# Cross-attention: the row maximum in two 16-bit parts, added by a second accumulating product, and query rows turned once

## What was changed

The first score product and the second now use the same turned queries, `QT`, kept for four batches. The maximum is written as two bf16 parts into columns of `m_parts` (16 columns for each half of the 128), turned by one transpose, copied to `mT`, and subtracted by a second product that accumulates onto each score product: its left side, `minus_rows`, has -1 in the rows of its head's parts and 0 elsewhere, equal in every column. `m_parts`, `mT` and `minus_rows` lie in the memory of `w_pairs`, which the first block has finished with, and GpSimd fills `minus_rows` and clears `m_parts` at the start of the stage.

```diff
--- before.py
+++ after.py
@@ -270,10 +270,13 @@
         frames = W2_raw[:].rearrange("p a b -> p (a b)")
         v_frame = frames[:, 0:2 * H * HC].rearrange("p (b c) -> p b c", b=2)
         outT = frames[:, 2 * H * HC:2 * H * HC + 2 * P]
-        QT, QmT, KT = QKT[:, 0:2], QKT[:, 2:4], QKT[:, 4:8]
+        QT, KT = QKT[:, 0:4], QKT[:, 4:8]
         m2 = sb("m2", [P, H])
-        m_neg = sb("m_neg", [P, H])
-        m_rest = sb("m_rest", [P, 1, H])
+        MR = 2 * HG
+        minus_rows = w_pairs[:, 0:HG * P].rearrange("p (g k) -> p g k", g=HG)
+        m_parts, mT = (w_pairs[:, (HG + n) * P:(HG + n + 2) * P].rearrange("p (b q) -> p b q", b=2) for n in (0, 2))
+        minus_part = sb("minus_part", [P, HR, HG])
+        minus_head = sb("minus_head", [P, HG])
         PT = W1_raw[:].rearrange("p (a h) q -> p a h q", a=2)
         sum2 = sb("sum2", [P, H])
         rsum2 = sb("rsum2", [P, H])
@@ -489,6 +492,10 @@
 
             return ap.rearrange("p (h d) -> p h d", h=H)
 
+        def max_part(b, part):
+
+            return m_parts[:, b].rearrange("p (r x) -> p r x", r=HR)[:, :, part:MR:2].rearrange("p r g -> p g r")
+
         def banks(a):
 
 
@@ -722,7 +729,14 @@
                 ch(pool.memset(QK[:, :, :, :, 6 * HD:HS], 0.0))
                 ch.settle()
                 ch(pool.memset(QK[:, :, 0, :, 6 * HD], 1.0))
-                pool.memset(QK[:, :, 1, :, 6 * HD + 1:6 * HD + 4], 1.0).then_inc(pads_ready, 1)
+                ch(pool.memset(m_parts, 0.0))
+                own = minus_ident[:].rearrange("p (r x) -> p r x", r=HR)
+                ch(pool.tensor_tensor(minus_part[:], own[:, :, 0:MR:2], own[:, :, 1:MR:2], ALU.add))
+                ch.settle()
+                ch(pool.tensor_tensor(minus_head[:], minus_part[:, 0], minus_part[:, 1], ALU.add))
+                ch.settle()
+                pool.tensor_tensor(minus_rows, bc(minus_head[:], P), ones[:].unsqueeze(1).broadcast_to((P, HG, P)),
+                                   ALU.mult).then_inc(pads_ready, 1)
 
             def prepare_frames():
 
@@ -1109,13 +1123,19 @@
                                             ident16[:])
                     last.then_inc(ready, 1)
 
-                def half_scores(a, left, right, used, ready):
-
+                def half_scores(a, left, right, ready, largest=None):
+
+                    used = 6 * HD + 1
                     for g in range(HG // 2):
                         for r in range(HR):
                             rows = slice(HS * r, HS * r + used)
                             last = pe.matmul(PS[:, 2 * a + r, g * P:(g + 1) * P], left[rows, HG // 2 * a + g, :],
-                                             right[rows, HG // 2 * a + g, :], start=True, stop=True)
+                                             right[rows, HG // 2 * a + g, :], start=True, stop=largest is None)
+                        if largest is not None:
+                            for r in range(HR):
+                                rows = slice(HS * r, HS * r + used)
+                                last = pe.matmul(PS[:, 2 * a + r, g * P:(g + 1) * P], minus_rows[rows, HG // 2 * a + g, :],
+                                                 largest[rows, :], start=False, stop=True)
                     last.then_inc(ready, 1)
 
                 def route_step(j):
@@ -1143,7 +1163,7 @@
                             pe.wait_ge(w_split, E)
                         after(pe, p_ready, 2 * (k - 5) + a + 1)
                         after(pe, max_done, 2 * (k - 3) + a + 1)
-                        half_scores(a, QT[:, i % 2], KT[:, i], 6 * HD + 1, score_psum)
+                        half_scores(a, QT[:, i], KT[:, i], score_psum)
                 l, i = divmod(j - 1, TB)
                 if there(-l):
 
@@ -1177,7 +1197,7 @@
                     after(pe, m_ready, k - 2)
                     after(pe, qT_ready, k - 1 if there(-((j - 3) // TB)) else B)
                     after(pe, qmT_ready, k - 3)
-                    spread(4, i, 0, qmT_psum)
+                    pe.transpose(PS[:, 4, 0:P // 2].bitcast(BF16), m_parts[:, i % 2, :], ident16[:]).then_inc(qmT_psum, 1)
                 l, i = divmod(j - 2, TB)
                 if there(-l):
 
@@ -1210,7 +1230,9 @@
 
                         after(pe, max_done, 2 * (k - 2) + a + 1 if there(-((j - 3) // TB)) else 2 * B)
                         after(pe, p_ready, 2 * (k - 5) + a + 1)
-                        half_scores(a, KT[:, i], QmT[:, i % 2], 6 * HD + 4, scoreT_psum)
+                        if u == 1 and j == 1:
+                            after(pe, pads_ready, 1)
+                        half_scores(a, KT[:, i], QT[:, i], scoreT_psum, mT[:, i % 2, :])
 
                 half_shifted(0)
                 route_step(j)
@@ -1549,8 +1571,7 @@
                 l, i = divmod(j - 4, TB)
                 if there(-l):
                     after(act, qmT_psum, k - 2)
-                    act.copy(QmT[:, i % 2].rearrange("p a d -> p (a d)"), PS[:, 4, :].bitcast(BF16)
-                             ).then_inc(qmT_ready, 1)
+                    act.copy(mT[:, i % 2, :], PS[:, 4, 0:P // 2].bitcast(BF16)).then_inc(qmT_ready, 1)
 
                 def half_exp(a):
                     l, i = divmod(j - 5, TB)
@@ -1563,8 +1584,8 @@
                 l, i = divmod(j - 2, TB)
                 if there(-l):
                     after(act, qT_psum, k)
-                    after(act, score_psum, 2 * (k - 2))
-                    act.copy(QT[:, i % 2].rearrange("p a d -> p (a d)"), PS[:, 4, :].bitcast(BF16)
+                    after(act, scoreT_psum, 2 * (k - 4))
+                    act.copy(QT[:, i].rearrange("p a d -> p (a d)"), PS[:, 4, :].bitcast(BF16)
                              ).then_inc(qT_ready, 1)
                 half_exp(1)
                 if route_turn(u) and j == 0:
@@ -2175,6 +2196,7 @@
                 def half_max(a):
 
                     if there(-((j - 3) // TB)):
+                        after(dve, m_ready, k - 2)
                         after(dve, score_psum, 2 * (k - 2) + a + 1)
                         dve.tensor_reduce(half_heads(m2[:], a), banks(a).rearrange("p r (g t) -> p r g t", t=P),
                                           AX.X, ALU.max).then_inc(max_done, 1)
@@ -2211,17 +2233,13 @@
 
 
                     after(dve, max_done, 2 * (k - 1))
-                    parts3 = QK[:, i, 0, :, 6 * HD + 1:6 * HD + 4]
-                    step(dve.tensor_scalar(m_neg[:], m2[:], -1.0, -0.1 * NEG, ALU.mult, ALU.min))
+                    after(dve, qmT_psum, k - 3)
+                    m = m2[:].rearrange("p (g r) -> p g r", r=HR)
+                    high = max_part(i % 2, 0)
+                    step(dve.tensor_scalar(high, m, 0.1 * NEG, None, ALU.max))
                     settle()
-                    step(dve.tensor_copy(parts3[:, :, 0], m_neg[:]))
-                    settle()
-                    step(dve.tensor_tensor(m_rest[:, 0], m_neg[:], parts3[:, :, 0], ALU.subtract))
-                    settle()
-                    step(dve.tensor_copy(parts3[:, :, 1], m_rest[:, 0]))
-                    settle()
-                    dve.tensor_tensor(parts3[:, :, 2], m_rest[:, 0], parts3[:, :, 1], ALU.subtract
-                                      ).then_inc(m_ready, 1)
+                    dve.scalar_tensor_tensor(max_part(i % 2, 1), m, 0.1 * NEG, high, ALU.max, ALU.subtract
+                                             ).then_inc(m_ready, 1)
                 if there(2) and u != T + 1:
                     if j == 2:
                         second_stats(u)
```

## What the kernel has to compute

```python
qh = proj(q, Wq, bq); kh = proj(k, Wk, bk); vh = proj(v, Wv, bv)      # 16 heads of 8
scores = jnp.einsum('bhqd,bhkd->bhqk', qh, kh) / jnp.sqrt(hd)
scores = jnp.where(mask[:, None, None, :], -jnp.inf, scores)
w = jax.nn.softmax(scores, axis=-1)
out = jnp.einsum('bhqk,bhkd->bhqd', w, vh)
x = _layernorm(x + out)
```

## Baseline

| what | value |
|---|---|
| median of 3 runs | 703.71 us (701.25 to 704.7) |
| the profiled execution: its own time | 700.64 us |
| its span | 698.9 us |
| PE busy | 536.1 us (77%) |
| PE weight loads busy | 439.6 us (63%) |
| DVE busy | 554.2 us (79%) |
| ACT busy | 475.1 us (68%) |
| POOL busy | 476.9 us (68%) |
| mean granted TensorE clock | 0.919 of full speed |

### One profiled run, no edit

The page is one execution under the profiler, slowest core; times in us unless marked ns, Lnnn a source line. Parts: engine busy times, 40 slices in busy tenths (PEclk is TensorE's granted clock), DMA queues, the critical chain, the costliest instruction groups (busy, mean ns, idle before and its releaser), DMA issues.

```text
span 698.9 us, 19343 instructions
## 1 busy us (share of the span) xinstructions
PE 536.1 (77%) x6294; PEld 439.6 (63%) x6308; DVE 554.2 (79%) x1699; ACT 475.1 (68%) x975; POOL 476.9 (68%) x655
## 2 busy tenths in 40 slices
PE   1588889998989856878787878877679999997200
PEld 0277878777879845656565656655458889886200
DVE  4999899999996577687979889798778756687584
ACT  4666689887984565778877887777645555667415
POOL 6367688877886274655678898787557776577653
PEclk9789999999999957899999999999699999999655
DMA  6711222222122524354410100001132333531241
GB/s 173 235 13 20 24 22 25 23 23 25 22 39 64 174 86 151 137 220 152 191 49 23 38 32 30 19 19 36 52 92 83 100 102 102 162 111 48 78 118 60
DMA packets 113106, 55.39 MB, mean 79 GB/s; under 512 B 70624, under 2 KB 103840, under 8 KB 113024
## 3 DMA queue, kind: packets, MB, share of 16 engines
q1 hardware_dynamic: 103984, 25.46, 16.2%
q10 hardware_dynamic: 4496, 19.02, 6.9%
q0 software_dynamic: 4544, 9.84, 4.0%
HBM read 21.25 MB, written 33.05 MB: 78 GB/s over the span
## 4 chain that ended last, share of the span: by engine, by line
PE 34%; DVE 32%; ACT 14%; issue 10%; DMA 4%; POOL 3%; SPq 1%; ACTq 0%; DVEq 0%; POOLq 0%
PE PS L996 11%; DVE m L2179 5%; DVE PS L1916 3%; ACT W_raw L1559 3%; PE PS L1289 2%; PE PS L1306 2%; DVE bn L1861 2%; PE PS L1308 2%; PE PS L1307 2%; DMA W_raw<-in_L_ffn_W_dram 2%; PE PS L1107 2%; DVE W_raw L2292 2%; PE PS L1291 1%; PE PS L1290 1%; PE PS L1117 1%
## 5 line engine op out<-in xcount | busy, mean ns | idle before, releaser
L996 PE MATMUL PS<-prod,ident 128*128 128x144 f32 x1024 | 137.4, 294 | 8.5 <-DVE hctx L1896 8.2
L996 PEld LDWEIGHTS PS<-prod,ident 128*128 128x128 f32 x1024 | 131.6, 196 | 16.3 <-issue 9.1
L765 POOL TENSOR_TENSOR prod<-prod,v 128x2048 f32<-128x2048 f32 x32 | 117.5, 3672 | 31.2 <-ACT prod L1403 31.2
L885 POOL DMA_INDIRECT ys<-W_raw,ids x78 | 76.5, 981 | 29.7 <-issue 18.9
L2179 DVE TENSOR_REDUCE m<-PS 128x8 f32<-128x1024 f32 x64 | 77.8, 1216 | 21.1 <-PE PS L1117 21.1
L2292 DVE SCALAR_TENSOR_TENSOR W_raw<-PS,W_raw 128x512 f16<-128x512 f32 x78 | 52.1, 688 | 36.1 <-ACT W_raw L1624 36.1
L825 POOL DMA_INDIRECT xs<-Y,spot_u x64 | 64.2, 1003 | 23.3 <-issue 13.5
L1916 DVE TENSOR_REDUCE PS<-pair_sq 128x128 f32<-128x1024 f32 x64 | 75.0, 1219 | 0.0
L1117 PE MATMUL PS<-prod 52*128 52x128 bf16 (+1 forms) x1024 | 52.6, 230 | 29.2 <-ACT W_raw L1559 11.6
L1559 ACT ACTIVATE W_raw<-PS 128x1024 f32<-128x1024 f32 x64 | 66.0, 1032 | 5.7 <-PE PS L1117 5.7
L853 POOL TENSOR_SCALAR pair_sq<-qk_rest 128x128 bf16<-128x128 f32 x128 | 68.1, 553 | 0.0
(11 more groups left out here) (321 smaller groups left out, 1535.9 us busy)
## 6 DMA issues: line engine op xcount, KB each, us to landing
xs<-pad ACTq DMA_DIRECT2D x16, 1152.0 KB, 4.7
Y<-xs SPq DMA_DIRECT2D x39, 144.0 KB
W_raw<-ys SPq DMA_DIRECT2D x16, 256.0 KB, 3.2
W_raw<-in_L_ffn_W_dram SPq DMA_DIRECT2D x1, 2048.0 KB
shuffle<-hctx SPq DMA_DIRECT2D x32, 64.0 KB, 3.0
Y<-shuffle SPq DMA_DIRECT2D x32, 64.0 KB, 1.8
cs<-in_ctx_dram SPq DMA_DIRECT2D x8, 256.0 KB
out_dram<-W_raw SPq DMA_DIRECT2D x8, 256.0 KB, 2.3
```

The source lines that it names most:

```text
L765: pool.tensor_tensor(rows[:, :, 0:D].rearrange("p t (d h) -> p t d h", d=HD), a.broadcast_to((P, H, HD, H)), v.broadcast_to((P, H, HD, H)) ...
L885: pool.indirect_dma_start(ys[:], bass.IndirectOffsetOnAxis(ap=ids[:, j % KD, s:s + 1].bitcast(U32), axis=0), ou[j % OD][:, s, :], None).th ...
L996: last = pe.matmul(PS[:, 6, 0:TC], ident[:], prod2[:, i % 2, TC * t:TC * (t + 1)], start=(t == 0), stop=(t == H - 1))
```

## A guess before measuring

VectorE's chain of waits, passing through ScalarE in one slot of four, was taken as the bound, no engine being full; 0.7 us over 32 slots made 22 us, about 16 coming through: 688 us, range 680 to 697.

## Measured

New time over old: 0.9892, so faster.

The change takes 695.18 us (median of 6 runs, 693.9 to 695.85) where the kernel before, on the same chip, takes 702.48 us: 7.3 us less, ratio 0.9892, 95% interval 0.9868 to 0.9917. That is 1.1% faster; forecast were 688 us and about 16 us less, range 680 to 697.

The account below looks back on a forecast made before the run.

Parts of the forecast that it names:

- VectorE carries the chain, and its part is worth 0.65 to 0.7 us a slot: Row maximum in the cross-attention loop: three of five small VectorE operations and three settles go, 0.65 to 0.7 us less per slot.
- ScalarE's copy falls from 1004 ns to about 0.3 us, where the chain passes through ScalarE: ScalarE's copy for QmT becomes an eighth as wide: 0.7 us less, just where the chain of waits passes through ScalarE.
- TensorE about equal, +0.1 us a slot: TensorE in each cross-attention slot drops seven of eight transposes and adds 16 products: about equal, +0.1 us.
- Of 22 us, 16 come through, about 0.5 us a slot, with GpSimd's idle time of about 1 us a slot as the limit: Over 32 slots, 0.7 us each makes 22 us; GpSimd's roughly 1 us idle late in the stage leaves about 16 us.
- The forecast's way to slower: 16 accumulating products queue ahead of each exponential, 0.4 us more for each half: 10 us lost, 713 us; slower 0.06.
- GpSimd's new constants: At the stage's start, a 128x1024 product of an estimated 1.9 us; at most 3 us in all, mostly in idle time.

## Afterwards

### Why the prediction was right in kind and twice too large

In this part a slot is the time from one batch to the next in the cross-attention loop, a tile is four slots, and a clean tile is one in which the granted clock stayed at 1.00.

**Main cause.** The kernel became faster by 7.3 us (702.48 to 695.18) because VectorE's work on the row maximum got shorter, and VectorE is the engine through which most slots' chain of waits runs. Five small operations in a row, 35.5 us in the trace, became two, 18.0 us. With this part alone on the kernel before, 695.41 us were measured (ratio 0.9907), the whole of the gain. It isn't the only part that is worth something: the change with VectorE's time put back still took 698.37 us, 4.3 us less than before, through ScalarE's shorter copy and the changes on TensorE. The two do not add: VectorE's part gives 7.25 us alone and 3.2 us on top of the rest, the rest 4.3 us alone and 0.2 us on top of VectorE's part.

**"VectorE carries the chain, and its part is worth 0.65 to 0.7 us a slot": right.** The two operations took 283 and 279 ns, not the 200 that was estimated, but busy time fell by 17.5 us over 32 slots and, with three gaps fewer, that makes about 0.65 us a slot. With VectorE's time put back by three idle operations, three slots of four returned to the lengths of before (7.33, 7.28, 7.25 against 7.35, 7.28, 7.25 us).

**"ScalarE's copy falls from 1004 ns to about 0.3 us, where the chain passes through ScalarE": right, for one slot in four.** It took 258 ns. In the same experiment the fourth slot, and that one only, went from 8.05 to 7.27 us, and the kernel took 698.37 us. In the change whole, where the other three slots are shorter too, this slot takes 7.70 us.

**"TensorE about equal, +0.1 us a slot": close.** It is 8.1 us busier over the span (536.1 to 544.2), 0.25 us a slot, but part of that is the lower clock in its records.

**"Of 22 us, 16 come through, about 0.5 us a slot, with GpSimd's idle time of about 1 us a slot as the limit": the step that failed, in its size.** Measured were 7.3 us. GpSimd was named but given too much room: the idle time was read from busy sums, and most of it is gaps between GpSimd's own instructions. In a clean tile of the kernel before it was busy 25.67 of 29.92 us, but it waited for its input only twice, 0.92 + 0.66 = 1.6 us, 0.4 us a slot. In a clean tile the change gains 29.93 - 28.17 = 1.76 us, 0.44 us a slot, close to the 0.5 of the forecast; over the stage it gains 250.64 - 242.92 = 7.7 us in one trace and 9.4 in another, 0.24 to 0.29 a slot. So the small room in a clean tile explains little of what is missing; most of it is lost in the other tiles.

That GpSimd has to do with it is shown by leaving out about 1.2 us a slot of its work (the lowest bf16 part and the mask's row): the change then took 687.48 us (four runs, 684.01 to 692.01) and the kernel before, so relieved, 704.94 us, a gain of 17.5 us, about the size that was forecast. GpSimd's relief was worth 7.7 us after the change and nothing before it (704.94 against 702.66 us). Over 370 to 430 us, where GpSimd had waited 3.2 us for its input before, it did not wait for it at all in the second trace of the change and in that of VectorE's part alone; in the first trace of the change it waited 3.9 us there, but that stretch holds two slots of 10.28 and 9.19 us at the low clock.

**How the rest is lost stays open.** Removing GpSimd's work shortens a clean tile by just 0.39 us. What the traces do show outside such tiles is the clock. In the first trace of the change the granted clock fell from 1.00 to 0.50 in four slots (those that end with batches 10, 17, 21 and 25), which took 1.97 + 1.48 + 2.58 + 1.49 = 7.52 us more than slots of the same phase without a fall, in this or another trace; in the second it fell in three (batches 10, 18 and 29), 1.70 + 4.74 + 1.49 = 7.93 us more; in the kernel before in two (batches 17 and 29), 0.61 + 1.48 = 2.09 us. The differences, 5.4 and 5.8 us, are most of what is missing. The Trainium skill ("TensorE: Matmul & The Clock Gate", Part 1) lists the same two levels, 1.2 GHz for an idle and 2.4 GHz for a busy engine. The traces agree on the levels, 0.50 and 1.00; ahead of the falls shown TensorE was idle only in part, busy 1.56 of 3.00 us and 1.17 + 0.89 of 4.00 us.

But that the falls are how GpSimd's lateness costs time is not shown. In each of the two traces of the change just one fall, at 379 and at 358 us, came right after TensorE had waited for GpSimd (0.73 and 1.76 us); the others came after waits for other engines or for nothing that the profile shows. They come at other places in the two traces of the same kernel. The relieved change has one too, after a wait for GpSimd of 0.78 us (its slot took 11.37 us). And idle products in TensorE's waits moved the falls but not the time (694.87 against 696.33 us, intervals overlapping). All this rests on one trace for each kernel, two for the change.

**The forecast's way to slower did not come.** It was that 16 accumulating products would hold up each exponential. ScalarE did wait for the products before its exponentials, 11.8 us against 5.7 before, but this was less than the savings.

**GpSimd's new constants cost nothing visible.** The 128x1024 product took 1.90 us, as estimated, and the first two batches stand 17.40 us apart in both traces.

**The number.** 695.18 us lies in the range of 680 to 697, near its upper end, and the gain is less than half of the 16 us that the sum gave. The direction was forecast with 0.86 for faster; it came, clear of noise (interval 0.9868 to 0.9917), at less than half of the size.

### What to carry to other kernels

When two engines share the chain of waits, a saving on either works in those slots where the chain passes through it; put one back at a time and look at the slots, not the total. Before you sum savings, take the busiest engine that the change does not touch, add up its own work for a full period with its issue gaps, and treat what is left as the ceiling: here GpSimd had 1.6 us of real waiting in a tile of 29.9 us, and the forecast of 2 us a tile was above it. That is an upper bound and no forecast: a clean tile gained 1.76 us, as GpSimd's own work took 0.2 us less too, but over the whole stage only about half of that came. A cheap test of who holds a gain back is to relieve the suspect in both kernels and compare the gaps (here 7.3 us without, 17.5 us with).

### What was unexpected of the hardware

- Relieving GpSimd by about 1.2 us a slot made the kernel before slower, 704.94 us against 702.66 (ratio 1.0029, interval above 1); its tile went from 29.93 to 7.42 + 7.52 + 7.47 + 7.92 = 30.33 us. No run shows why.
- VectorE's two remaining operations on 16 columns took 283 and 279 ns on average, longer than each of the five before (183 to 247 ns). The same two instructions with three more small ones ahead of them took 241 and 245 ns, so it is not only their form; what else it is no run shows.
- The clock of the same kernel fell at 304, 348, 379 and 410 us in one execution and at 303, 358 and 436 us in another (between 300 and 450 us), and the two medians, 695.18 and 696.33 us, are close, their ranges overlapping (693.9 to 695.85 and 691.36 to 697.58 us).
